# First bias of the expert blocks as a one-lane product of TensorE, Gelu read straight from PSUM

## The diff under test

The bias is put into the PSUM bank by a product of a row of ones (1 x 128) with the row of `b1` of the block's expert (1 x 256), as the first of now five products of the group. Gelu reads that bank. The addition of VectorE, its buffers `pre` and the semaphore `hb` are gone; where `hb` was waited for, `gel` is.

```diff
--- before.py
+++ after.py
@@ -1654,7 +1654,7 @@
     nc, cst = b.nc, b.cst
     ident = cst[:, 0:128]
     with ExitStack() as ctx:
-        sb, ps, s = b.tools(ctx, "xt xts hid hb gel ht hts sec ysb cbt cbs bb bbs acc")
+        sb, ps, s = b.tools(ctx, "xt xts hid one gel ht hts sec ysb cbt cbs bb bbs acc")
         XB, YB, GB = 4, 3, 6
         x_in = [b.semaphore(f"x_in{i}") for i in range(XB)]
         y_out = [b.semaphore(f"y_out{i}") for i in range(YB)]
@@ -1664,7 +1664,7 @@
         b2 = over("b2", [EXP0, D], 8 * D)
         xT = [over(f"xT{i}", [P, KC, P], i * D) for i in range(2)]
         y = [over(f"y{i}", [P, D], (2 + i) * D) for i in range(YB)]
-        pre = [over(f"pre{i}", [P, HID0], 5 * D + i * HID0) for i in range(2)]
+        one = over("one", [1, P], 5 * D)
         h = [over(f"h{i}", [P, HID0], 6 * D + i * HID0) for i in range(2)]
         hT = [over(f"hT{i}", [P, 2, P], 7 * D + i * HID0) for i in range(2)]
         xg = [b.vals[:, i, :] for i in range(XB)]
@@ -1721,12 +1721,16 @@
             def hidden(k):
                 of[k] = expert_of(pe, words, regs, k)
                 pe.wait_ge(s.xts, k + 1)
+                if k == 0:
+                    pe.wait_ge(s.one, 1)
                 if k >= 2:
-                    pe.wait_ge(s.hb, k - 1)
+                    pe.wait_ge(s.gel, k - 1)
+                nc.tensor.matmul(hidb[k % 2][:, 0:HID0], one[:, :], b.b1[0:1, bass.ds(of[k], 1), :].rearrange("p e n -> p (e n)"),
+                                 start=True, stop=False)
                 for c in range(KC):
                     last = nc.tensor.matmul(hidb[k % 2][:, 0:HID0], xT[k % 2][:, c, :],
                                             b.wall[:, bass.ds(of[k], 1), c * HID0:(c + 1) * HID0].rearrange("p e n -> p (e n)"),
-                                            start=(c == 0), stop=(c == KC - 1))
+                                            start=False, stop=(c == KC - 1))
                 last.then_inc(s.hid, 1)
 
             def turn_h(k):
@@ -1765,7 +1769,7 @@
                 for t in range(nt):
                     last = nc.tensor.transpose(xTb[n % 2][:EXP0, t * P:(t + 1) * P], b.comb[:, t0 + t, :], ident)
                 last.then_inc(s.cbt, 1)
-            pe.wait_ge(s.hb, BLOCKS)
+            pe.wait_ge(s.gel, BLOCKS)
             for t in range(NT):
                 pe.wait_ge(s.cbs, t // 4 + 1)
                 if t >= 2:
@@ -1783,10 +1787,10 @@
                 nc.scalar.activation(xT[k % 2][:, :, :], xTb[k % 2][:, :].rearrange("p (c n) -> p c n", c=KC), ACT.Copy).then_inc(s.xts, 1)
 
             def gelu(k):
-                act.wait_ge(s.hb, k + 1)
+                act.wait_ge(s.hid, k + 1)
                 if k >= 2:
                     act.wait_ge(s.ht, k - 1)
-                nc.scalar.activation(h[k % 2][:, :], pre[k % 2][:, :], ACT.Gelu_apprx_tanh).then_inc(s.gel, 1)
+                nc.scalar.activation(h[k % 2][:, :], hidb[k % 2][:, 0:HID0], ACT.Gelu_apprx_tanh).then_inc(s.gel, 1)
 
             def turned_h(k):
                 act.wait_ge(s.ht, k + 1)
@@ -1807,31 +1811,12 @@
         @block.vector
         def _(dve):
             v = nc.vector
-            words = [dve.value_load(b.experts[0:1, w:w + 1], min_val=0, max_val=2 ** 21 - 1) for w in range(4)]
-            reg0 = dve.alloc_register()
-            reg1 = dve.alloc_register()
-            reg2 = dve.alloc_register()
-            regs = [reg0, reg1, reg2]
-
-            def biased(k):
-                e = expert_of(dve, words, regs, k)
-                dve.wait_ge(s.hid, k + 1)
-                if k >= 2:
-                    dve.wait_ge(s.gel, k - 1)
-                v.tensor_tensor(pre[k % 2][:, :], hidb[k % 2][:, 0:HID0], b.b1[:, bass.ds(e, 1), :].rearrange("p e n -> p (e n)"),
-                                ALU.add).then_inc(s.hb, 1)
-
-            dve.wait_ge(b.wall_in, 16 * (2 * EXP0 + 2))
-            biased(0)
+            v.memset(one[:, :], 1.0).then_inc(s.one, 1)
             for k in range(BLOCKS):
-                if k + 1 < BLOCKS:
-                    biased(k + 1)
                 dve.wait_ge(s.sec, k + 1)
                 if k >= YB:
                     dve.wait_ge(y_out[k % YB], 16 * (k // YB))
                 v.tensor_copy(y[k % YB][:, :], secb[k % 2][:, :]).then_inc(s.ysb, 1)
-            for r in regs:
-                dve.free_register(r)
             for n, (t0, nt) in enumerate(GRP):
                 dve.wait_ge(s.cbt, n + 1)
                 v.tensor_copy(combT[:, t0 * P:(t0 + nt) * P], xTb[n % 2][:EXP0, 0:nt * P]).then_inc(s.cbs, 1)
```

## The program it belongs to

```python
NUM_EXPERTS, TOP_K, HIDDEN, INTERMEDIATE = 8, 2, 512, 256
_, top_idx = jax.lax.top_k(probs, TOP_K)
for e in range(NUM_EXPERTS):
    h = jax.nn.gelu(xf @ W1[e] + b1[e])
    y = h @ W2[e] + b2[e]
    out = out + comb[:, e:e + 1] * y
```

## Where the time went without the edit

| what | value |
|---|---|
| median of three runs | 1978.2 us (1973.58 to 1980.06) |
| the profiled execution, own time / span | 1981.46 us / 1979.7 us |
| TensorE busy over the span | 1637.9 us, 83% |
| VectorE busy over the span | 1177.1 us, 59% |
| ScalarE busy over the span | 499.3 us, 25% |
| the 27 expert blocks, first to last product of L1727 and L1745 | 1024.9 to 1138.8 us |

### Its profile

How to read it: one execution, slowest core, us unless ns; L and a number is a source line. 1 busy time by engine, 2 the same in 40 slices (tenths; PEclk the granted TensorE clock), 3 DMA queues, 4 the chain that set the end, 5 groups by cost and what they waited for, 6 DMA issues and landing times. The chain is left out here.

```text
span 1979.7 us, 22683 instructions
## 1 busy us (share of the span) xinstructions
PE 1637.9 (83%) x6859; PEld 982.3 (50%) x6859; DVE 1177.1 (59%) x2691; ACT 499.3 (25%) x956; POOL 765.5 (39%) x701
## 2 busy tenths in 40 slices
PE   5797996677768999979839939989949899889857
PEld 5443544334333444435426614654738678555643
DVE  8788241799997999962242252361432762776433
ACT  4300323222232112212213302121122253443230
POOL 1677775577725777732012140050262010322100
PEclk9798997799988999989869959999969898787778
DMA  5123103777724666654024341100020000000002
GB/s 135 47 64 99 6 5 105 216 224 220 235 83 129 196 202 193 196 160 144 32 90 129 106 127 43 48 12 0 1 67 7 1 1 22 0 1 1 1 1 78
DMA packets 95708, 169.73 MB, mean 86 GB/s; under 512 B 38468, under 2 KB 43742, under 8 KB 95338
## 3 DMA queue, kind: packets, MB, share of 16 engines
q0 software_dynamic: 35440, 100.52, 18.6%
q1 hardware_dynamic: 60153, 67.69, 10.3%
HBM read 139.25 MB, written 28.73 MB: 85 GB/s over the span
## 5 line engine op out<-in xcount | busy, mean ns | idle before, releaser
L1263 POOL DMA_INDIRECT s_vbuf<-v_dram,s_recs x166 | 198.0, 1193 | 96.0 <-POOLq L109 39.9
L927 POOL DMA_INDIRECT s_kbuf<-k_dram,s_recs x166 | 157.4, 948 | 78.0 <-issue 36.6
L1307 PE MATMUL s_acc<-s_vw,s_ohf 128*128 128x512 f32 x332 | 184.4, 637 | 0.4 <-DVE s_vw L1291 0.4
L1034 PE MATMUL s_psQ<-s_qh,s_ohT 128*128 x166 | 92.8, 559 | 56.6 <-DVE s_prod L997 36.3
L1303 PE MATMUL s_acc<-s_ohd,s_ohb 128*128 128x512 bf16 (+1 forms) x498 | 118.1, 346 | 12.8 <-DVE s_ohf L1289 12.8
L669 POOL DMA_INDIRECT rec_dram<-s_rec,s_rowid x84 | 113.8, 1355 | 34.3 <-issue 29.5
L385 POOL DMA_INDIRECT rec_dram<-s_rec,s_rowid x76 | 91.7, 1207 | 76.2 <-issue 76.2
L997 DVE TENSOR_TENSOR s_prod<-s_psQ,s_kbuf 128x512 f32<-128x512 f32 x166 | 113.2, 682 | 5.8 <-PE s_psQ L1035 4.2
L1291 DVE TENSOR_TENSOR s_vw<-s_vbuf,s_W 128x512 f32<-128x512 f32 x166 | 113.6, 684 | 1.1 <-DMA s_vbuf<-v_dram,s_recs 1.1
L1303 PEld LDWEIGHTS s_acc<-s_ohd,s_ohb 128*128 128x128 bf16 x498 | 48.0, 97 | 131.4 <-issue 111.7
L969 DVE TENSOR_REDUCE s_W<-s_prod 128x8 f32<-128x512 f32 x166 | 112.2, 676 | 0.0
(11 more groups left out here) (487 smaller groups left out, 3657.7 us busy)
## 6 DMA issues: line engine op xcount, KB each, us to landing
s_wall<-in_L_ffn_W SPq DMA_DIRECT2D x16, 512.0 KB
y_slots<-s_y SPq DMA_DIRECT2D x27, 256.0 KB, 2.1
AT_dram<-s_A SPq DMA_DIRECT2D x10, 640.0 KB, 4.2
s_w<-in_L_mix_WqkvT SPq DMA_DIRECT2D x3, 1024.0 KB, 7.8
s_kbuf<-k_dram,s_recs POOLq DMA_INDIRECT x166, 3.9
s_vbuf<-v_dram,s_recs POOLq DMA_INDIRECT x166, 3.8
rec_dram<-s_rec,s_rowid POOLq DMA_INDIRECT x160
k_dram<-s_xn_rows SPq DMA_DIRECT2D x10, 256.0 KB, 2.1
```

Of the source, the lines that this page charges most:

```text
L927: nc.gpsimd.indirect_dma_start(out=kbuf[t % KB][:, :], out_offset=None, in_=b.k_dram, in_offset=bass.IndirectOffsetOnAxis(ap=recs[:, t, 2: ...
L1034: nc.tensor.matmul(psQ[t % 4][:, :], lhs, qh[:, bass.ds(g, 1), :].rearrange("p t d -> p (t d)"), start=True, stop=False)
L1263: nc.gpsimd.indirect_dma_start(out=vbuf[t % VB][:, :], out_offset=None, in_=b.v_dram, in_offset=bass.IndirectOffsetOnAxis(ap=recs[:, t, 2: ...
L1307: nc.tensor.matmul(into(3, D), ohf[i][:, :], vw[i][:, :], start=False, stop=False, skip_group_check=True).then_inc(s.used, 1)
```

## Expected

TensorE was taken to bound the expert blocks: 26 blocks at 0.43 us are 11.2 us, plus 0.4 us in the first block, together +11.6 us. Forecast 1989.8 us, range 1984.5 to 1994.5, slower with chance 0.90.

## Timing with the edit

Slower: a run takes 0.97% more time than it did.

The changed kernel takes 1995.49 us (median of 9 runs), beside 1976.74 us before on the same chips. The ratio is 1.0097, with a 95% interval of 1.0078 to 1.0116. That is 19.2 us slower (0.0097 x 1976.74), between 15.4 and 22.9 us, where +11.6 us was forecast. The profiled execution took 2003.65 us, with a span of 2001.9 us, which makes it one of the longer ones; what follows is read from stretches of it, not from the whole.

The account below looks back on a forecast made before the run.

Parts of the forecast that it names:

- TensorE bounds the blocks: In the 27 expert blocks TensorE is busy 20.00 of 20 us, and no other engine sets the pace.
- The addition taken off VectorE saves nothing in these blocks: In the expert blocks, taking the 0.42 us addition away saves nothing, since Gelu already ends 0.97 us before TensorE needs it.
- The one-lane product costs what its columns cost, 0.43 us: On TensorE in the expert blocks, columns alone set the added product's time: 0.43 us per block, 11.2 us over 26.
- The first block: There TensorE waits for Gelu: 0.46 us of addition and handover saved, about 0.84 us for a fifth product; net +0.4 us.
- The stages behind move as a whole: The stages after the expert blocks start after a barrier and only shift in time as a whole.

## Afterwards

### Why the prediction got the direction right and the size wrong

**The main cause.** The kernel became 19.2 us slower (ratio 1.0097, 1.0078 to 1.0116) because TensorE, which had no idle time in the expert blocks, got a fifth product per block that holds it for 0.82 us: 0.43 us for its 256 columns, and 0.39 us for two changes between products of 128 lanes and of one lane. A block went from 4.10 to 4.92 us, and 26 blocks of 0.82 us are 21.3 us; with about 1 us of the first block that makes up the 22.2 us by which the blocks, from their first product on, grew in the trace (113.95 to 136.15 us).

**TensorE bounds the blocks: right.** It was read from 20.00 us of busy time in 20 us before. Every edit of its work showed up in full in the period: 4.10, 4.54, 4.92 and 5.35 us per block with no bias product, with one of 128 lanes, with one of one lane and with two of one lane.

**The addition taken off VectorE saves nothing in these blocks: right.** The Gelu had ended 0.97 us before TensorE came to its result. With the addition gone and no bias product at all a block still took 4.10 us, and the kernel 1976.37 us, 0.9984 (0.9965 to 1.0002) of the time before.

**The one-lane product costs what its columns cost, 0.43 us: the step that failed.** The prediction took each of the four products' 0.43 us for the fifth and said that no row prices the depth. For the product alone the 0.43 us holds: a second one-lane product right behind the first added 0.43 us to a block. What was left out is the change of depth before and behind it. Between two products of 128 lanes here, the weight load of the next one starts 0.11 or 0.21 us before its product, under the one that runs. At the change it starts with its product, and the products follow each other later. The four starts that bound the one-lane product in the changed kernel show it: 0.10 us more before it, 0.20 us more until the first product of W1, and 0.10 us more within the four of W1. With two one-lane products in a row, each of the two changes cost about 0.2 us. The same bias as a product of 128 lanes, 127 of them zeros, took 0.39 us less per block, and the kernel was at 1.0046 (1.0029 to 1.0062) of the time before, +9.1 us; the interval, 5.7 to 12.3 us, holds the +11.6 us that were forecast for a product without such changes.

The Trainium skill has a rule that bears on this, in "TensorEngine Tiling (Array Packing)", Key Properties: "Changing tiling mode (not just tile) drains the TensorE", and under When to Use Tiling it puts row tiling at a contract dimension of 64 or less. The runs agree: one lane beside 128 cost 0.39 us for the way in and out, and 96 lanes beside 128 cost nothing. The traces show the late weight loads and the lost time; they don't show a mode. That a mode changes there is a reading of them by this rule, and not shown; depths between 1 and 96, which would test it, weren't run with this product.

**Rows of the kernel before did bear on it.** The performer stage of the kernel before has products of 10 lanes among those of 128, two of 128 and one of 10 in turn. The fence has the weight loads of these products of 512 columns (L2258), and below them products of the same columns, all of 128 lanes, four to a row (L167). The granted clock was 1.00 at both places.

```profile
1825.40 0.30 PEld L2258 LDWEIGHTS s_bank<-s_qp,s_cx 128*128 128x128 f32 x2 [0.24 <-issue]
1826.07 0.18 PEld L2258 LDWEIGHTS s_bank<-s_qp,s_cx 10*128 10x128 f32 x1 [0.37 <-issue]
1826.48 0.30 PEld L2258 LDWEIGHTS s_bank<-s_qp,s_cx 128*128 128x128 f32 x2 [0.24 <-issue]
...
1885.91 1.09 PE L167 MATMUL s_bank<-s_WH,s_xh 128*128 128x512 f32 x4
1886.84 1.09 PE L167 MATMUL s_bank<-s_WH,s_xl 128*128 128x512 f32 x4
```

Four products of 128 lanes take 0.93 us (1885.91 to 1886.84), so three should take 0.70 us, by estimate. The trio with 10 lanes takes 1.08 us, from the load at 1825.40 to that at 1826.48. The 0.38 us over is close to what the two changes of depth cost in the blocks (0.39 us). No run took the 10 lanes away, so that they are the cause there isn't shown.

The same stage has products of one lane too, so the statement that no row prices that depth doesn't hold. There are eight of them in a row, 266 columns each, with nothing of another depth between them. The first line of the fence is one of the windows view; its 0.50 is the granted clock.

```profile
1631.10:1638.00 6.90, 6.90 (x17) 5.14 (x16) 3.34 (x4) 3.22 (x8) 2.51 (x1) 0.50 0.39 147
...
1631.12 7.46 PE L2229 MATMUL s_bank<-s_cT,s_ones 1*128 1x266 f32 x16
...
1635.95 0.39 ACT L2318 ACTIVATE s_ks<-s_bank 128x266 f32<-128x266 f32 x1 [0.49 <-PE s_bank L2229]
1636.84 0.39 ACT L2318 ACTIVATE s_ks<-s_bank 128x266 f32<-128x266 f32 x1 [0.49 <-PE s_bank L2229]
```

ScalarE reads each result as it comes, one every 0.89 us. An estimate from the 0.43 us of 256 columns at a clock of 1.00 is 0.89 us (2 x 0.43 x 266 / 256). So the run of one-lane products gives the columns' price that the prediction took, and the trio pointed at the price of the change that it left out.

**The first block: right in sign, small either way.** It was put at +0.4 us: 0.84 us for a fifth product, less 0.46 us for the addition and its handover. The fence is the first block of the changed kernel.

```profile
1023.53 1.21 PE L1728 MATMUL s_bank<-s_b,s_one 1*128 x2 [1.47 <-DMA s_b<-in_L_ffn_b]
...
1024.67 3.78 PE L1731 MATMUL s_bank<-s_wall,s_xT 128*128 x8
1028.49 0.38 ACT L1793 ACTIVATE s_h<-s_bank 128x256 f32<-128x256 f32 x1 [4.49 <-PE s_bank L1731]
```

From the first product to the start of the Gelu it took 4.00 us before (1024.85 to 1028.85) and 4.96 us here (1023.53 to 1028.49), so about +1.0 us. The new product took 1.14 us to the next one, not 0.84; with 128 lanes of depth it took 1.01 us there, so 0.13 us of the miss is the change of depth. The four products behind it took 3.82 us until the Gelu, where they took 3.54 us until the addition before. The granted clock was 0.50 throughout here and 0.66 already in the last full microsecond of these products (1027 to 1028) before. The kernel without any bias product took 3.82 us as well, so the new product isn't what made them longer; why the clock rose earlier in the trace before stays open.

**The stages behind move as a whole: borne out, within the spread of the traces.** The profiled execution has 22.2 us more of span, and the blocks, from their first product on, have 22.2 us more; they began 1.3 us earlier. The stretch from the last block to the SAGE stage took 53.2 us before and 52.2 us after, and from there to the end of the span it was 787.7 and 790.0 us. These differences of 1 to 2 us aren't explained by the change; executions of one kernel differ by more.

**The range.** It ended at 1994.5 us and the median is 1995.49. Above the forecast it left 4.7 us, or 0.18 us per block, for a product whose price the prediction itself said no row gave; the price missed was 0.39 us per block.

### What to carry to other kernels

Before work is moved onto another engine, ask which engine has no idle time in that stage: an addition that nobody waits for is free on VectorE, and the same addition as a product costs its columns on a full TensorE. A product of one lane among products of 128 cost more than its columns here, 0.82 us instead of 0.43 us; where such a product must be, fill the depth with zero rows or put several of them side by side, so that two changes of depth serve them all. And where a term of the sum is taken from a shape that isn't the new one, search the trace for the nearest shape in any stage, both among its own kind and among others, and let the range hold what is found.

### What the runs showed of the hardware

- A border, the change between a one-lane and a 128-lane product, costs TensorE about 0.2 us at a granted clock of 1.00 (0.39 us for the two), and there the weight load starts with its product instead of 0.11 or 0.21 us ahead of it. One-lane products in a row pay it once on each side: the second of two added 0.43 us.
- 96 lanes beside 128 pay nothing: 4.54 us per block, as with 128. In the performer stage of the kernel before, two products of 128 lanes and one of 10, 512 columns each, took 1.08 us, where three of 128 lanes should take 0.70 us by the 0.93 us of four.
- The depth itself changes no time: a product of 256 columns and float32 took 0.43 to 0.44 us with 1, with 96 and with 128 lanes, apart from the borders. Of the weight load the Trainium skill says the same, in "TensorE: Matmul & The Clock Gate", under "Step-by-step: what each phase is for": its timing goes by the columns, and "row count K doesn't matter here". The traces agree: the two loads of the bias product took 0.29 us with one lane and 0.30 us with 96 and with 128.
- ScalarE's Gelu of 128 x 256 took 0.38 us from PSUM and 0.42 us from SBUF.
